# Three-layer attention on one core: a second x buffer, new orders, weights folded beside the first keys, and attention values that come out transposed

**Trace summary.** How to read it: one execution, slowest core, us unless ns; L and a number is a source line. 1 busy time by engine, 2 the same in 40 slices (tenths; PEclk the granted TensorE clock), 3 DMA queues, 4 the chain that set the end, 5 groups by cost and what they waited for, 6 DMA issues and landing times.

```text
span 1235.3 us, 21633 instructions
## 1 busy us (share of the span) xinstructions
PE 1085.4 (88%) x6654; PEld 524.9 (42%) x6654; DVE 1004.8 (81%) x1849; ACT 936.7 (76%) x1653; POOL 762.7 (62%) x609
## 2 busy tenths in 40 slices
PE   3677799999999999999999989999999999998856
PEld 3243344444444444444444444444444444444422
DVE  5666979888897988889897988889798888989360
ACT  2465788787978888787888878798888888787642
POOL 4363866667575766766576666757576676757250
PEclk8679999999999999999999999999999999999966
DMA  5000010100010000000000010001000001000000
GB/s 125 16 13 22 20 24 10 34 17 25 20 31 17 25 21 14 25 26 25 17 27 24 9 34 17 25 19 32 17 25 22 12 26 27 26 18 18 5 13 9
DMA packets 25109, 28.87 MB, mean 23 GB/s; under 512 B 10564, under 2 KB 12532, under 8 KB 25076
## 3 DMA queue, kind: packets, MB, share of 16 engines
q1 hardware_dynamic: 20424, 26.89, 8.0%
q10 hardware_dynamic: 4652, 1.57, 0.7%
HBM read 10.87 MB, written 4.98 MB: 13 GB/s over the span
## 4 chain that ended last, share of the span: by engine, by line
PE 56%; DVE 20%; issue 12%; ACT 6%; DMA 2%; SPq 2%; POOL 1%; DVEq 0%; POOLq 0%; ACTq 0%
PE psS L442 10%; PE psJ L521 9%; PE psJ L512 9%; PE psO L468 5%; DVE W L776 4%; PE psT L397 4%; DVE E L751 4%; DVE W L759 3%; PE psS L439 3%; DVE neg L744 3%; PE psJ L493 2%; PE psJ L519 2%; PE psJ L485 2%; PE psJ L501 2%; DVE neg L780 2%
## 5 line engine op out<-in xcount | busy, mean ns | idle before, releaser
L924 POOL TENSOR_TENSOR W<-W,rden 128x512 f32<-128x512 f32 x192 | 201.4, 1049 | 255.5 <-DVE rden L769 255.3
L917 POOL TENSOR_TENSOR W<-W,decay 128x512 f32<-128x512 f32 x192 | 244.3, 1272 | 161.0 <-DVE W L759 161.0
L928 POOL TENSOR_TENSOR W<-W,neg 128x512 f32<-128x512 f32 x192 | 316.1, 1646 | 11.4 <-DVE neg L780 11.4
L759 DVE TENSOR_TENSOR_SCAN W<-E,keep 128x512 f32<-128x512 f32 x192 | 267.3, 1392 | 8.3 <-ACT E L593 7.9
L442 PE MATMUL psS<-kx,kh 128*64 128x512 f32 x768 | 213.6, 635 | 0.0
L744 DVE TENSOR_REDUCE neg<-psS 128x8 f32<-128x512 f32 x192 | 129.0, 672 | 96.6 <-PE psS L442 96.5
L593 ACT ACTIVATE E<-E 128x512 f32<-128x512 f32 x192 | 120.2, 626 | 66.0 <-DVE E L751 65.6
L468 PEld LDWEIGHTS psO<-vx,PT 128*64 128x64 f32 x3072 | 116.1, 141 | 126.3 <-issue 109.5
L598 ACT ACTIVATE W<-W,small 128x512 f32<-128x512 f32 x192 | 138.0, 719 | 35.0 <-POOL W L924 34.9
L776 DVE SCALAR_TENSOR_TENSOR W<-W,psS 128x512 f32<-128x512 f32 x192 | 129.5, 674 | 13.3 <-ACT W L609 13.3
L512 PE MATMUL psJ<-xfT,w1T 128*128 128x512 f32 x256 | 132.8, 623 | 3.7 <-DVE xfT L820 3.7
(11 more groups left out here) (102 smaller groups left out, 1396.0 us busy)
## 6 DMA issues: line engine op xcount, KB each, us to landing
kx<-kh SPq DMA_DIRECT2D x384, 32.0 KB, 1.9
xT<-in_ctx SPq DMA_DIRECT2D x16, 256.0 KB, 2.6
xT<-in_x SPq DMA_DIRECT2D x16, 256.0 KB, 2.7
out<-outT SPq DMA_DIRECT2D x16, 256.0 KB, 2.0
skew<-hidden ACTq DMA_DIRECT2D x1, 768.0 KB
hT<-skew ACTq DMA_DIRECT2D x2, 384.0 KB, 5.5
kx<-in_L_xattn_w SPq DMA_DIRECT2D x1, 512.0 KB, 4.1
w1T<-in_L_xattn_w SPq DMA_DIRECT2D x1, 512.0 KB, 5.8
```

Of the source, the lines that this page charges most:

```text
L759: nc.vector.tensor_tensor_scan(W[t][:, ::-1], E[t][:, 1:H * S + 1][:, ::-1], keep[:, BMASK[layer]][:, ::-1], 0.0, ALU.add, ALU.mult).then_ ...
L917: nc.gpsimd.tensor_tensor(W[t][:], W[t][:], decay[:, layer], ALU.mult).then_inc(decay_done, 1)
L924: nc.gpsimd.tensor_tensor(per_head(W[t][:]), per_head(W[t][:]), over_keys(rden1[:, t]), ALU.mult).then_inc(dist_done, 1)
L928: nc.gpsimd.tensor_tensor(per_head(W[t][:]), per_head(W[t][:]), over_keys(neg2[:, t]), ALU.add).then_inc(shift2_done, 1)
```

**Old kernel.**

| | before |
|---|---|
| median of 3 runs | 1237.03 us (1236.67 to 1237.08) |
| profiled execution: its own time, its span | 1237.03 us, 1235.3 us |
| PE busy | 1085.4 us (88%) |
| DVE busy | 1004.8 us (81%) |
| ACT busy | 936.7 us (76%) |
| POOL busy | 762.7 us (62%) |
| chain of waits, by engine | PE 56%, DVE 20%, issue 12%, ACT 6% |
| first score product starts (in the chain) | 34.77 us |
| granted TensorE clock, mean | 0.96 |

**Computes.**

```python
def attention(q, k, v, src_mask, dam, zero_pad, gammas):       # q is k: one projection
    scores = einsum('bhqd,bhkd->bhqk', q, k) / sqrt(dk)
    sc = softmax(where(damb, scores, NEG)) * smb * damb
    dist = sqrt(clip((sum(sc) - cumsum(sc)) * |i - j|, 0, None))
    te = clip(exp(dist * -softplus(gammas)), 1e-05, 1e5)
    scores = softmax(where(damb, where(smb, scores * te, NEG), NEG))
    if zero_pad: scores = scores.at[:, :, 0, :].set(0.0)       # layer 2: first query gets nothing
    return einsum('bhqk,bhkd->bhqd', scores, v)
def transformer_layer(bmask, query, key, values, apply_pos, p):
    k = q = heads(key @ p['kW'].T + p['kb']); v = heads(values @ p['vW'].T + p['vb'])
    x = layernorm(query + concat(attention(...)) @ p['oW'].T + p['ob'], ln1)
    if apply_pos: x = layernorm(x + relu(x @ p['w1'].T + p['b1']) @ p['w2'].T + p['b2'], ln2)
    return x
y = transformer_layer(1, ctx, ctx, ctx, True, P(0))
x = transformer_layer(1, x, x, x, False, P(1))
return transformer_layer(0, x, x, y, True, P(2))
```

**Modification.**

`weighted` now takes the values as the weights: for each pair of heads and each sequence the block-diagonal `vx` (128x32) is loaded and the exponentials stream through, so the result comes out transposed, features on the partitions. The sums come from a block of ones, `head_sum`, once per pair of heads, repeated over the 16 rows of a head: the reciprocal is taken of 128x128 elements instead of 128x8. The job `attT` (four transposes and a ScalarE copy) goes; the bias of the values is folded into that of the projection. A buffer `xres` holds x for the residual, and `xT` is loaded again once the value product is through. `prepare_weights` runs at the start of round 0, after the first keys of round -1; the raw weights have buffers of their own, and the zeros of `kx[2]` are written by GpSimd. `SCHEDULE` and the orders of PE, ACT and DVE are new.

```diff
-VW = 2 * DK + 2
+VW = 2 * DK
...
 SCHEDULE = {
...
-    6: [('value', 0, 0, 0)],
-    7: [('key', 1, 0, 0)],
-    8: [('value', 1, 0, 0), ('var', 1, -1, 1)],
-    9: [('attT', 2, -2, 0)],
-    10: [('proj', 2, -2, 0)],
...
+    4: [('value', 0, 0, 0)],
+    6: [('ff2', 0, -1, 0)],
+    7: [('var', 0, -1, 2), ('key', 1, 0, 0)],
+    10: [('proj', 1, -1, 0), ('value', 1, 0, 0), ('var', 1, -1, 1)],
+    12: [('proj', 2, -2, 0)],
...
-def rounds(eng, step):
+def rounds(eng, step, rest=None):
...
+        if i == 0 and rest:
+            rest()
...
+        xres = sb("xres", [P, 2, TOK])
-        rden2 = sb("rden2", [P, TB, HP, 2])
-        att = sb("att", [P, L, TB, D])
-        attT = sb("attT", [P, TOK])
+        attT = sb("attT", [P, L, TOK])
+        head_sum = sb("head_sum", [P, 2 * DK])
+        rden2 = sb("rden2", [P, P])
...
+                        if kind == "value" and layer < 2 and exists(i, c) and exists(i, c + 1):
+                            sp.wait_ge(ready["key"], job_count(i, "key", layer, c))
+                            sp.wait_ge(ready["value"], job_count(i, "value", layer, c))
+                            sp.dma_start(xT[:, layer], x_groups[layer][i + (c + 1)]).then_inc(x_loaded[layer], 16)
                         if kind == "proj" and layer < 2 and exists(i, c) and exists(i, c + 1):
                             sp.wait_ge(ready["proj"], job_count(i, "proj", layer, c))
-                            sp.dma_start(xT[:, layer], x_groups[layer][i + (c + 1)]).then_inc(x_loaded[layer], 16)
+                            sp.dma_start(xres[:, layer], x_groups[layer][i + (c + 1)]).then_inc(xres_loaded[layer], 16)
...
                 for g in range(HP):
-                    for b in range(BT):
-                        last = nc.tensor.matmul(psO[b * S:(b + 1) * S, g * VW:(g + 1) * VW],
-                                                PT[t % 2][:, g, b * S:(b + 1) * S], vx[layer][:, t * BT + b, g, :],
-                                                start=True, stop=True)
+                    rows = slice(g * VW, (g + 1) * VW)
+                    nc.tensor.matmul(psO[rows, P:2 * P], head_sum[:], PT[t % 2][:, g, :], start=True, stop=True)
+                for b in range(BT):
+                    for g in range(HP):
+                        rows, q = slice(g * VW, (g + 1) * VW), slice(b * S, (b + 1) * S)
+                        last = nc.tensor.matmul(psO[rows, q], vx[layer][:, t * BT + b, g, :], PT[t % 2][:, g, q], start=True, stop=True)
                 last.then_inc(weighted_ready, 1)
...
-                elif kind == "attT":
                     pe.wait_ge(att_done, tile_no(i, layer, c, TB))
-                    transposes(dst, [att[:, layer, t, :] for t in range(TB)], ready[kind])
...
-                    nc.tensor.matmul(dst[:], oWT[:, layer], attT[:], start=False, stop=True).then_inc(ready[kind], 1)
+                    nc.tensor.matmul(dst[:], oWT[:, layer], attT[:, layer], start=False, stop=True).then_inc(ready[kind], 1)
...
 @@ @block.tensor @@
             def step(i, r):
                 jobs(i, PARTS * r)
+                stage(i, r, 1, causal)
                 stage(i, r, 3, logitsT)
                 jobs(i, PARTS * r + 1)
-                stage(i, r, 1, causal)
                 stage(i, r, -1, scores)
+                stage(i, r, 3, weighted)
                 jobs(i, PARTS * r + 2)
-                stage(i, r, 3, weighted)
...
-                nc.vector.reciprocal(rden2[:, t], att_parts[:, :, 2 * DK:VW]).then_inc(rden2_done, 1)
+                nc.vector.reciprocal(rden2[:], psO[:, P:2 * P]).then_inc(rden2_done, 1)
...
 @@ @block.vector @@
             def step(i, r):
-                norms(i, PARTS * r + 1, 2, affine)
                 stage(i, r, 1, scan)
-                stage(i, r, 0, max1)
                 stage(i, r, 1, den1_of)
+                norms(i, PARTS * r + 1, 2, affine)
+                stage(i, r, 0, max1)
+                stage(i, r, 0, shift1)
+                stage(i, r, 1, rden1_of)
+                norms(i, PARTS * r + 2, 2, scale)
                 norms(i, PARTS * r, 2, scale)
-                stage(i, r, 0, shift1)
                 stage(i, r, 2, logits)
-                norms(i, PARTS * r, 2, affine)
-                stage(i, r, 1, rden1_of)
                 stage(i, r, 4, rden2_of)
                 stage(i, r, 4, attend)
+                norms(i, PARTS * r + 2, 2, affine)
+                norms(i, PARTS * r, 2, affine)
+                norms(i, PARTS * r + 1, 2, scale)
                 stage(i, r, 2, max2)
-                norms(i, PARTS * r + 2, 2, scale)
-                norms(i, PARTS * r + 1, 2, scale)
-                norms(i, PARTS * r + 2, 2, affine)
```

More of the change, by code:

```diff
@@ L51 @@
 SCHEDULE = {
-    1: [('acc', 0, -1, 0), ('acc', 0, -1, 1), ('acc', 0, -1, 2), ('ff2', 0, -1, 0)],
-    3: [('attT', 1, -1, 0), ('var', 0, -1, 2)],
-    5: [('proj', 1, -1, 0)],
-    6: [('value', 0, 0, 0)],
-    7: [('key', 1, 0, 0)],
-    8: [('value', 1, 0, 0), ('var', 1, -1, 1)],
-    9: [('attT', 2, -2, 0)],
-    10: [('proj', 2, -2, 0)],
[L60 to L76, removed]
+    0: [('acc', 0, -1, 0)],
+    1: [('acc', 0, -1, 1)],
+    3: [('acc', 0, -1, 2)],
+    4: [('value', 0, 0, 0)],
[3 more added lines that the diff above has]
+    12: [('proj', 2, -2, 0)],
+    13: [('var', 2, -2, 1)],
+    15: [('value', 2, -1, 0), ('key', 2, -1, 0)],
+    16: [('ff1', 2, -2, 0), ('ff1', 2, -2, 1)],
+    17: [('ff1', 2, -2, 2), ('acc', 2, -2, 0), ('acc', 2, -2, 1)],
+    21: [('ff1', 2, -2, 3)],
+    22: [('acc', 2, -2, 2)],
+    23: [('ff2', 2, -2, 0)],
+    25: [('var', 2, -2, 2), ('key', 0, 1, 0)],
+    28: [('proj', 0, 0, 0)],
+    29: [('var', 0, 0, 1)],
+    32: [('ff1', 0, 0, 0), ('ff1', 0, 0, 1), ('ff1', 0, 0, 2), ('ff1', 0, 0, 3)],
 }
@@ L256, in build @@
         hT = sb("hT", [P, FC, TOK])
[L258 to L261, removed]
+        oWn = sb("oWn", [P, L, D])
+        w2n = sb("w2n", [P, 2, DFF])
+        w1n = sb("w1n", [P, 2, DFF])
+        kWg = sb("kWg", [P, D])
+        vWg = sb("vWg", [P, D])
+        hkb = sb("hkb", [P, L])
         al = sb("al", [L * H, S, 2])
@@ L273, in build @@
         gammas_loaded = sem("gammas_loaded")
+        keys_loaded = sem("keys_loaded")
         weights_loaded = sem("weights_loaded")
+        folded = sem("folded")
         setup_pool = sem("setup_pool")
@@ L278, in build @@
         layer_zeroed = sem("layer_zeroed")
+        last_zeroed = sem("last_zeroed")
         mask_ready = sem("mask_ready")
@@ L305, in build @@
         att_done = sem("att_done")
-        kinds = ("key", "value", "attT", "proj", "var", "ff1", "ff2")
+        kinds = ("key", "value", "proj", "var", "ff1", "ff2")
         ready = {k: sem(f"{k}_ready") for k in kinds}
@@ L310, in build @@
         x_loaded = [sem(f"x_loaded{n}") for n in range(2)]
+        xres_loaded = [sem(f"xres_loaded{n}") for n in range(2)]
         kx_filled = [sem(f"kx_filled{n}") for n in range(L)]
-        padded = sem("padded")
         scaled = sem("scaled")
@@ L360, in _ @@
             sp.dma_start(xT[:, 0], x_groups[0][0]).then_inc(x_loaded[0], 16)
[L361 to L364, removed]
+            sp.dma_start(kWT[:], kW).then_inc(keys_loaded, 16)
+            sp.dma_start(cols[:], vectors).then_inc(keys_loaded, 16)
+            sp.dma_start(gam[:, 0, :], gammas.rearrange("l h a b -> (l h a b)").partition_broadcast(P)).then_inc(gammas_loaded, 16)
+            for dst, a in ((vWT, vW), (w1n, w1), (oWn, oW), (w2n, w2), (b1c, b1)):
                 sp.dma_start(dst[:], a).then_inc(weights_loaded, 16)
-            sp.dma_start(gam[:, 0, :], gammas.rearrange("l h a b -> (l h a b)").partition_broadcast(P)).then_inc(gammas_loaded, 16)
             def step(i, r):
@@ L370, in step @@
                     for _, kind, layer, c, _ in jobs_in(part, 1):
+                        if kind == "value" and layer < 2 and exists(i, c) and exists(i, c + 1):
+                            sp.wait_ge(ready["key"], job_count(i, "key", layer, c))
+                            sp.wait_ge(ready["value"], job_count(i, "value", layer, c))
+                            sp.dma_start(xT[:, layer], x_groups[layer][i + (c + 1)]).then_inc(x_loaded[layer], 16)
                         if kind == "proj" and layer < 2 and exists(i, c) and exists(i, c + 1):
                             sp.wait_ge(ready["proj"], job_count(i, "proj", layer, c))
-                            sp.dma_start(xT[:, layer], x_groups[layer][i + (c + 1)]).then_inc(x_loaded[layer], 16)
+                            sp.dma_start(xres[:, layer], x_groups[layer][i + (c + 1)]).then_inc(xres_loaded[layer], 16)
                         if kind == "key" and exists(i, c):
                             sp.wait_ge(done["key"], job_count(i, "key", layer, c))
-                            if first(i, c):
+                            if first(i, c) and layer < 2:
                                 sp.wait_ge(layer_zeroed, layer + 1)
+                            if first(i, c) and layer == 2:
```

(151 more changed lines are left out.)

8 lines of the change are left out of this document (3 added, 5 removed).

**Effect.** Change in run time: +1.4%.

| | before | after |
|---|---|---|
| median | 1236.85 us (1234.16 to 1237.08, 4 runs) | 1255.12 us (1249.82 to 1255.92, 4 runs) |
| ratio, 95% interval | | 1.0144 [1.0113, 1.0175] |
| profiled execution: its own time, its span | 1237.03 us, 1235.3 us | 1249.82 us, 1248.1 us |
| PE / DVE / ACT busy | 88% / 81% / 76% | 85% / 90% / 73% |

The change makes the kernel 18.3 us, 1.4%, slower. The page of after: busy time of each engine (share of the span, instructions), and the shares of the chain that ended last.

A forecast was written before the change was run, and what follows sets the result against it. The prediction took VectorE to become the bound in place of TensorE, through the wider reciprocal: 1237 + 25 lost in steady tiles - 12 given back at start and tail = 1250 us, range 1172 to 1280.

The forecast's parts named there:

- a cost of 5.5 to 8 ns an element: VectorE's reciprocal: 128 elements per partition estimated to take 0.85 to 1.2 us in place of 0.15 to 0.2.
- surplus: Reciprocal of 8 elements on VectorE: 207 ns after an idle stretch, above about 170 expected from multiplies and adds.
- VectorE becomes the bound: Steady rounds: VectorE was to work 5.9 to 6.2 us a tile, above TensorE's 5.75 with overlap.
- Its pace of 6.05 to 6.1 us a tile: Steady tiles with VectorE as the bound: about 6.05 to 6.1 us each, against 5.92 before.
- The old rows: Profile rows of the kernel before, in which VectorE works 5.19 us a tile, 62.28 of 71 us.
- about 5.75 us a tile: TensorE's need in steady state after the change, if the four column groups of the value product overlap.
- about 5.6 where the prediction lets it set the pace: Strongest opposing case: reciprocal at 1 ns an element, VectorE at 5.3 us a tile, kernel near 1175 us; faster had chance 0.38.
- the four column groups overlap: TensorE's value product, 24 matmuls a tile: about 0.3 us more with overlap, about 1.1 without.
- the 0.22 us a tile for the waits for x: TensorE's waits before the key products, 16.5 us over 75 tiles, were to go with the second buffer.
- Start and tail: Start (first scores at 34.77 us behind weight folding) and tail (three transposes with copies lost): about 12 us given back, roughly.
- 25 us lost: Loss over some 165 steady tiles, with VectorE as the bound at about 6.05 to 6.1 us a tile.

The follow-up runs named there:

- the sums twice: The changed kernel with the four products with the block of ones issued twice per tile: 1259.78 us, 0.4% over the change.

**Why the prediction was right, and which of its terms were not.**

Main cause: once the values come out transposed, the sums stand in all 128 columns, and VectorE takes a reciprocal of 128x128 elements, 951 ns a tile, in place of 128x8, 154 ns in the steady rounds. It then works 69.5 of 72 us, where TensorE works 64.5, and a round lasts 71.4 us. The changed kernel with a reciprocal of only 8 columns took 1185.98 us, and with the old value product put back 1191.32 us; the change as made took 1255.12 us. The kernel before with such a wide reciprocal added, and nothing else, took 1313.57 us in place of 1237.21. The rest of the change would have made the kernel 4% faster, and the reciprocal takes that back and 18 us more.

- The prediction read a cost of 5.5 to 8 ns an element from reciprocals of 8 elements that took some 36 ns longer than a multiply of that size should. The cost is right: 200 ns at 8 (the changed kernel with a reciprocal of only 8 columns) and 951 ns at 128 give (951 - 200)/120 = 6.3 ns an element, against 1.0 for a multiply. The Trainium skill, in "VectorE: DVE Perf Modes", section "First, the fixed hardware budget", says that the reciprocal is an iterative divide with a repeat count of 8; the trace agrees that it is far slower per element, and has 6.3 for the ratio.
- The way to that cost was luck in part. The reciprocal of 8 elements took 207 ns in the tail, but 154 in the steady rounds, right behind another reciprocal: less than the 170 of a multiply, which would have left no surplus. What the surplus is made of was not known before the runs, and the upper end of 8 ns is worked out from no row.
- VectorE becomes the bound: right. Its pace of 6.05 to 6.1 us a tile was set too high; 71.4/12 = 5.95 was measured, and VectorE's work is about 5.75 (69.5 of 72 us, in rounds of 71.4) in place of 5.9 to 6.2. The old rows were taken over unchanged, but in the new order the scan takes 1221 ns instead of 1388; the last section shows why.
- TensorE was to need about 5.75 us a tile (about 5.6 where the prediction lets it set the pace). With a reciprocal of only 8 columns it was 67.4/12 = 5.61. That the transposed product neither wins nor loses much there held: with that narrow reciprocal TensorE works 63.77 of 68 us, with the old product put back 64.06. The 24 instructions of the new product cost 0.84 us a tile against 0.64 for the 16 of the old, as the four column groups overlap.
- The term that failed in kind is the 0.22 us a tile for the waits for x. The second buffer alone, in the old orders, made the kernel slower (1255.7 us against 1237.21): a wait of the bound engine was counted as time won, but the engine then waited for the attention products (its waits from 560 to 1000 us came to 31.1 us before and 29.5 with the buffer), and its clock fell once a round, where it had fallen in every fourth. Its busy time grew by 13.0 us. Only together with the new orders and the folding is there a gain; which of these carries it was not separated.
- Start and tail were to give back 12 us. In the profiled runs the tail, from the last fill of the keys to the end, became 5.4 us shorter (65.2 to 59.8), and the start gave nothing: the first scores begin at 25.9 us instead of 34.77, but the first exponentials stand behind the folding on ScalarE and begin at 39.95 us instead of 38.82.

So the sum, 25 us lost and 12 given back, came near the 18.3 us measured with both parts too large, and that they cancel is luck: in the profiled runs, 12.8 us apart, the rounds cost 17.3 us (from the second fill of the keys to the last), the tail gave 5.4, and the start lost 0.9.

**What to carry to other kernels.**

Before a layout is turned, count what each engine does per element afterwards: a sum that is repeated over rows to save a broadcast multiplies every operation on it, and the reciprocal is the dear one (6.3 ns an element here, against 1.0 for a multiply). A wait of the engine that sets the pace is worth what a run without it shows, since the next dependency of the same round may stand right behind it: here the wait for x went, the wait for the attention products doubled. When a change bundles a gain and a loss, undo its parts one by one; here the version to keep is the one with the old value product, 1191.32 us. A transposed product whose sums are inverted before they are spread over the rows was not tried.

**What the runs showed of the hardware that was not expected.**

- TensorE's clock: in the kernel before with the second x buffer alone, whose mean clock is 0.94, two idle microseconds in an otherwise busy round were followed by some three at the granted clock 0.50, in each of the twelve rounds from 200 to 1062 us. In the kernel before TensorE idles for x once in each of these rounds, 1.7 us in the mean, and the clock fell behind three of the twelve (idle for 1.68, 1.76 and 1.73 us).
- Products in separate column groups overlap. The timeline of the change (start, duration) has the eight 128-column products with the block of ones starting at 706.03 us and the next group at 706.28:

```profile
704.28 0.60 PE L408 MATMUL psT<-identf,W 128*128 128x128 f32 x4
704.72 0.38 PE L460 MATMUL psS<-mask_bias,identb 128*128 128x512 bf16 x1
...
706.03 0.43 PE L489 MATMUL psO<-PT,head_sum 128*32 128x128 f32 x8
...
706.28 0.41 PE L493 MATMUL psO<-PT,vx 128*32 128x64 f32 x16
```

  That is 31 ns each; the four transposes of the same width, which use all columns of the array, follow one another in 110 ns each (704.28 to 704.72). The Trainium skill, "TensorE: Matmul & The Clock Gate", section "Why this matters for your kernels", says that outputs in different column groups run at the same time; the trace agrees.
- A scan on VectorE waits for GpSimd. The scan over 512 elements took 1388 ns in the mean in the kernel before, 1278 with the wide reciprocal added to it, and 1214 to 1221 in the four kernels with the new orders (the change, that with the sums twice, with the narrow reciprocal, with the old product), with the same shape and data types. The timelines show what differs. In the kernel before, a scan that starts at 701.84 us, while a GpSimd instruction has 0.27 us to go, takes 1.36 us, and one that starts at 666.83 us, after GpSimd's instruction has ended, takes 1.22:

```profile
665.68 1.04 POOL L928 TENSOR_TENSOR W<-W,neg 128x512 f32<-128x512 f32 x1
666.83 1.22 DVE L759 TENSOR_TENSOR_SCAN W<-E,keep 128x512 f32<-128x512 f32 x1
...
701.07 1.04 POOL L924 TENSOR_TENSOR W<-W,rden 128x512 f32<-128x512 f32 x1 [1.91 <-DVE rden L769]
701.84 1.36 DVE L759 TENSOR_TENSOR_SCAN W<-E,keep 128x512 f32<-128x512 f32 x1
```

  From 200 to 1060 us of all seven traces, the 759 scans that start while GpSimd runs nothing take 1.21 to 1.23 us. The 266 others take 1.26 to 2.04 us, always what was left of the GpSimd instruction and 1.07 to 1.09 us more. They are 122 of 147 scans in the kernel before and 1 of 145 in the change: in the new order the scan comes first, and the GpSimd instruction that starts just behind it takes 1.89 us instead of 1.04:

```profile
704.47 1.22 DVE L782 TENSOR_TENSOR_SCAN W<-E,keep 128x512 f32<-128x512 f32 x1
704.63 1.89 POOL L953 TENSOR_TENSOR W<-W,neg 128x512 f32<-128x512 f32 x1 [1.23 <-DVE neg L803]
```
